# Convolution by pairs of output rows, from sums and differences of input rows and of kernel rows

## The chip, the cores and the metric

The kernel runs on the 8 NeuronCores of one Trainium2 chip, two images on each core, and no core waits for another. The metric is device time in microseconds, that of the slowest core. Below, PE is TensorE, DVE is VectorE, ACT is ScalarE, POOL is GpSimd and SP is SyncE.

## The reference, cut to what matters

```python
feat = unfold(x, 7, 7, stride 3, pad 3)            # x: (16, 128, 60, 108) -> 20 x 36 patches
h = einsum('blc,hc->blh', feat, W) + b             # a 7x7 convolution, 128 -> 128 channels, stride 3
h = h + attention(layernorm(h))                    # 8 heads, rotary positions, length 720
h = h + ffn_block(layernorm(h))                    # attention, layer norm, 8 experts, one per token
```

All of it is float32. The change is in the first line's convolution and in how the work behind it is started.

## The kernel before, in words

**The convolution.** For each of a core's two images there are two halves of ten output rows (360 positions). One half is summed in one PSUM bank (`CV` or `O`). Each of the 49 taps is one position of the 7x7 kernel: a 128x128 matrix of weights, times a strided window of the image. The products are fp32r; to keep float32's precision, image and weights are each split into a high part (rounded to fp32r) and a low part (the rest). `conv_tap` issues three products per tap: high by high, low weights by high image, high weights by low image. Two images, two halves, 49 taps and three products make 588 products of 360 columns.

The high parts are made by ACT (weights, and the first half's image) or DVE (`split_rows`, the other halves), and the low parts by DVE (`split_rows` L1099, `split_weights` L1105). POOL has no part in this. The rows come in chunks of 10 or 11 by SP's DMA queue, which also loads the constants.

**The work beside it.** The order of each engine's instructions is written by hand. `FIRST_AT` names the tap behind which PE issues each step of image 0's first chain: `mean`, `var`, the projections `q`, `qp`, `k`, `kp`, `v` (float32, 360 columns). DVE centres and turns them (`centre`, `turn`), POOL normalises (`normalise`) and makes rest parts (`rest`, `low`), ACT makes `high` and `middle`. From these parts SP stacks each head by six DMAs (`stack_heads`, 48 per image). PE waits for the stacked head in `maxima`, which multiplies queries by keys so that DVE can take a row maximum of each tile (`reduce_rows`, L1153). The 48 maxima of the first attention unit are issued between convolution taps from tap number 149 of 196 on (`MAX0_AT`); they go round a ring of six PSUM banks. POOL turns the maxima into bfloat16 parts (`row_max_parts`), and a long `memset` on POOL (`ones`) fills the stacks' rows of ones.

**Then the units.** Eight units (2 attentions, 2 images, 2 halves of the queries) of 12 steps follow. A step has four score products, their exponentials on ACT, the weighted sums on PE, and between them the maxima of the next unit and the chain of another image. The last stage sorts tokens by expert and runs the experts' tiles; the change leaves it as it is, but for when its constants are loaded.

## Time and profile before

| | us |
|---|---|
| median of 3 runs (514.08 to 515.92) | 515.03 |
| the profiled execution's own time | 514.68 |
| its span on the slowest core, first to last instruction | 512.9 |
| spans of the eight cores | 503.9 to 512.9 |
| PE busy | 461.3 |
| DVE busy | 313.4 |
| ACT busy | 276.4 |
| POOL busy | 136.4 |

The page gives busy time per engine; matmuls are pipelined, so that a single one shows a longer duration than the time until the next starts. What a stretch of the kernel is limited by is read from the waits and the order of time in that stretch.

### The profile page before, as it was taken

Reading aid. Unit: us, or ns where it says so; the run is one execution under the profiler, and the core shown is the slowest. Engines: PE = TensorE matmul, PEld = TensorE weight load, DVE = VectorE, ACT = ScalarE, POOL = GpSimd, SP = SyncE. Lnnn points to the kernel's source line nnn. Section 1 sums busy time; section 2 is a strip of 40 time slices with the busy share of each in tenths; the row PEclk is TensorE's granted clock in tenths of the full one; section 3 lists DMA queues with packets and bytes.
Section 4 is the critical chain, followed back from the end, with each engine's and each line's share of the span. In section 5 each row is a group of like instructions: output and inputs, shape, how many; then the busy total and the mean of one; then the engine's idle time right before and its main releaser. Section 6 shows DMA issues by size and latency. Waiting matters only on the chain. (4 is left out here: it accounts for less than half of the span.)

```text
span 512.9 us, 9721 instructions; the slowest of 8 cores (503.9 to 512.9 us)
## 1 busy us (share of the span) xinstructions
PE 461.3 (90%) x3026; PEld 312.8 (61%) x3026; DVE 313.4 (61%) x687; ACT 276.4 (54%) x682; POOL 136.4 (27%) x262
## 2 busy tenths in 40 slices
PE   4999999999997999999999999999999973669993
PEld 2999999998743444445445445454555431559993
DVE  3585509177686867877688678587886142243452
ACT  5400100101363886769877778877678871434661
POOL 3030201201342510324321235112212133044543
PEclk9999999999999999999999999999999996597998
DMA  7962701133000133400235000339700014324110
GB/s 196 272 206 86 193 1 47 32 72 73 2 1 2 39 69 72 121 1 5 60 74 141 23 1 20 72 73 195 147 7 3 1 29 106 109 65 96 36 36 27
DMA packets 22852, 36.01 MB, mean 70 GB/s; under 512 B 6091, under 2 KB 17260, under 8 KB 22738
## 3 DMA queue, kind: packets, MB, share of 16 engines
q1 hardware_dynamic: 21394, 32.30, 26.4%
q0 software_dynamic: 1408, 3.09, 2.1%
q8 instruction: 26, 0.43, 0.4%
q14 instruction: 24, 0.20, 0.1%
HBM read 23.44 MB, written 6.30 MB: 58 GB/s over the span
## 5 line engine op out<-in xcount | busy, mean ns | idle before, releaser
L1153 DVE TENSOR_REDUCE rm<-ring 120x1 f32<-120x360 f32 x384 | 184.0, 526 | 60.4 <-PE ring L605 56.5
L953 ACT ACTIVATE P<-ring 120x360 f32<-120x360 f32 x384 | 151.9, 476 | 41.7 <-PE ring L605 41.0
L605 PE MATMUL ring<-big 96*120 96x360 bf16 (+1 forms) x384 | 99.4, 327 | 2.8 <-ACT P L953 1.8
L605 PE MATMUL ring<-stack_second 96*120 96x360 bf16 (+1 forms) x384 | 97.8, 329 | 3.1 <-ACT P L953 1.9
L605 PEld LDWEIGHTS ring<-stack_second 96*120 96x120 bf16 (+1 forms) x384 | 47.7, 132 | 49.5 <-issue 31.2
L605 PEld LDWEIGHTS ring<-big 96*120 96x120 bf16 (+1 forms) x384 | 48.4, 132 | 40.9 <-issue 23.3
L605 PE MATMUL O<-x_parts,wch 128*128 128x360 f32 x196 | 59.8, 368 | 0.0
L1418 POOL CAST rmp<-rm 120x6 bf16<-120x6 f32 x96 | 20.3, 211 | 131.5 <-DVE rm L1162 109.7
L605 PE MATMUL CV<-x_parts,wch 128*128 128x360 f32 x196 | 52.8, 345 | 0.0
L605 PE MATMUL O<-P,v_second 120*32 120x360 f32 x384 | 39.0, 478 | 3.5 <-ACT P L953 3.5
L985 ACT ACTIVATE P<-ring,b 128x120 f32<-128x120 f32 x104 | 29.0, 364 | 22.4 <-PE ring L605 20.1
L605 PE MATMUL O<-P,v_first 120*32 120x360 f32 x384 | 39.0, 478 | 0.4 <-ACT P L953 0.4
L1517 POOL DMA_INDIRECT out<-y_rows,tile_rows x26 | 25.8, 994 | 49.2 <-DVE y_rows L1303 36.2
L605 PEld LDWEIGHTS O<-x_parts,wch 128*128 128x128 f32 x196 | 36.5, 190 | 2.0
L605 PEld LDWEIGHTS CV<-x_parts,wch 128*128 128x128 f32 x196 | 35.9, 190 | 0.6
L605 PE MATMUL ring<-sorted_tok,w_tile 128*128 128x120 f32 x208 | 30.3, 293 | 4.9 <-DVE w_tile L1290 4.9
L605 PE MATMUL O<-x_parts,wcl 128*128 128x360 f32 x98 | 33.1, 338 | 0.0
L605 PE MATMUL CV<-x_parts,wcl 128*128 128x360 f32 x98 | 33.1, 338 | 0.0
L945 ACT ACTIVATE big<-ring 32x360 bf16<-32x360 f32 x32 | 13.1, 455 | 34.5 <-PE ring L605 34.3
L605 PEld LDWEIGHTS ring<-sorted_tok,w_tile 128*128 128x128 f32 x208 | 27.8, 208 | 5.4 <-issue 5.4
L1429 POOL TENSOR_TENSOR nx<-xc,sq 128x360 f32<-128x360 f32 x11 | 11.3, 1027 | 69.9 <-ACT sq L910 69.6
L605 PE MATMUL ring<-w,P 128*120 x208 | 28.8, 284 | 0.8 <-ACT P L985 0.7
(147 smaller groups left out, 546.7 us busy)
## 6 DMA issues: line engine op xcount, KB each, us to landing
raw<-x SPq DMA_DIRECT2D x8, 594.0 KB, 5.2
big<-parts SPq DMA_DIRECT2D x96, 45.0 KB, 2.1
stack_second<-parts SPq DMA_DIRECT2D x96, 45.0 KB, 2.1
w<-c_w SPq DMA_DIRECT2D x16, 256.0 KB, 5.2
tile_rows<-sorted_rows SPq DMA_DIRECT2D x5, 483.8 KB, 7.8
sorted_rows<-c_empty SPq DMA_DIRECT2D x1, 1935.0 KB, 21.2
raw<-x SPq DMA_DIRECT2D x3, 540.0 KB, 3.7
big<-w_conv SPq DMA_DIRECT2D x2, 640.0 KB, 9.7
```

What stands on the lines that cost most here:

```text
L605: return nc.tensor.matmul(out_ap, lhsT, rhs, start=start, stop=stop, skip_group_check=True, **kw)
L945: nc.scalar.activation(stack[i][SROWS:C, 0, 2 * j + e, cols(qh)], half(use)[SROWS:C, :], ACT.Copy).then_inc(read[slot(use)], 1)
L953: nc.scalar.activation(P[n % NP][:, j % 2, :], half(use)[0:KB, :], ACT.Exp, scale=SCALE).then_inc(read[slot(use)], 1)
L985: last = nc.scalar.activation(hid[tile_no(g, t) % 2][:, f, :], bank(use)[:, f * SLOTS:(f + 1) * SLOTS], ACT.Gelu_apprx_tanh, bias=K["b1"][ ...
L1153: nc.vector.tensor_reduce(rm[u % 2][:, n // 2, n % 2:n % 2 + 1], half(use)[0:KB, :], AX.X, ALU.max).then_inc(read[slot(use)], 1)
L1418: nc.gpsimd.tensor_copy(part, whole).then_inc(rowmax_part, 1)
L1429: nc.gpsimd.tensor_tensor(nx[i][:, cols(hf)], xc[:, cols(hf)], sq[:, cols(hf)], ALU.mult).then_inc(n_ready, 1)
L1517: nc.gpsimd.indirect_dma_start(out[:, :], bass.IndirectOffsetOnAxis(ap=tile_rows[g][:, t, TOKEN:TOKEN + 1].bitcast(I32), axis=0), y_rows[n ...
```

## The change: what it does

Output rows 2r and 2r+1 are computed as a pair. Their input rows are three rows apart, so by rows modulo 3 the seven kernel rows fall into three phases: kernel rows 1 and 4, rows 2 and 5, and rows 0, 3 and 6. For a phase with two kernel rows, the four products of a pair of output rows are replaced by three: one of a difference of input rows with kernel row a, one of another difference with kernel row b, and one of an input row with the sum of both kernel rows. For the phase with three kernel rows, six are replaced by four, with kernel rows (0 + 6 + 3) / 2 and (0 + 6 - 3) / 2. That makes ten *kinds* (`KINDS`) of seven taps each in place of 14 row positions: 2 images, 10 kinds, 7 taps and 3 products are 420 products of 360 columns. They are summed in four banks per image; `fold` and `conv_rows` on DVE combine these into the output rows, and `shared_sum` on ACT adds the bias.

Each kind is prepared as a whole: ten rows of 114 columns (1140 elements per partition). Eight of the ten kinds of an image need `combine`, an addition or a subtraction of two sets of rows: POOL does it (`turn_rows`), except for the very first kind, which DVE does in two pieces. ACT makes the high part (`high_rows`), DVE the low part (`low_rows`). The parts have three buffers (`X_BUFFERS`), the combined rows two. Weights are 10 groups of 7x128 elements in place of 49 taps; two sums of groups are made by DVE (`add_weights`), three by POOL (`sum_weights`). The host lays `x` out by phases with the padding, so a load is one phase of one image (1.17 MB).

PE's taps now number 140 (`CONV_TAPS`), seven per kind. The chain of image 0 and the maxima move to other taps, 36 of unit 0's 48 maxima stay beside the convolution (in a ring of four banks), 12 go to the first two steps of unit 0, and unit 1's maxima in unit 0 begin two steps later. The constants of the last stage are loaded after the convolution.

Lines of the diff that only hold an engine's place are left out, as are the removed lines.

```diff
+KINDS = (
+    (1, 0, (1, -1), 0, 0), (1, 2, (1, -1), 1, 3), (1, 1, None, 2, 1),
+    (2, 0, (1, -1), 3, 0), (2, 2, (1, -1), 4, 3), (2, 1, None, 5, 1),
+    (0, 1, (2, 1), 6, 1), (0, 2, (1, -1), 7, 2), (0, 0, (2, -1), 8, 0), (0, 3, (1, -1), 9, 3),
+)
+NK = len(KINDS)
+LOAD_KINDS = ((0, 3), (3, 6), (6, NK))
+RAW_PHASES = (1, 2, 0)
...
+X_BUFFERS, T_BUFFERS = 3, 2
+KH_ORDER = (1, 4, 2, 5, 0, 3, 6)
...
-FIRST_AT = {"mean.0": 50, "var.0": 63, "q.0": 70, "qp.0": 70, "k.0": 70, "kp.0": 72, "v.0": 70, "mean.1": 104, "var.1": 115,
-            "q.1": 122, "qp.1": 122, "k.1": 122, "kp.1": 127, "v.1": 132}
-MAX0_AT, MAX0_TAPS = 149, 40
+FIRST_AT = {"mean.0": 73, "mean.1": 73, "var.0": 77, "var.1": 80, "q.0": 84, "qp.0": 84, "k.0": 84, "kp.0": 86,
+            "q.1": 89, "qp.1": 90, "k.1": 92, "kp.1": 93, "v.0": 96, "v.1": 98}
+MAX0_AT, MAX0_TAPS, MAX0_FIRST = 101, 30, 36
+EARLY_RING = 4
+OWN_STEPS = 2
-MAX_STEPS = ((0, 10), (1, 10))
+MAX_STEPS = ((OWN_STEPS, 10),) + ((1, 10), (0, 10)) * 4
...
+        def combine(eng, k, half=None):
+            _, _, first, (second, sign), _, _ = kind_of(k)
+            n = load_no(k)
+            return eng.tensor_tensor(turned_of(k, half), rows_from(n, k, first, half), rows_from(n, k, second, half),
+                                     ALU.add if sign > 0 else ALU.subtract)
...
+        W_SOURCE = ((0, 1.0), (1, 1.0), (0, 1.0), (2, 1.0), (3, 1.0), (2, 1.0), (1, 0.5), (0, 0.5), (4, 1.0), (6, 1.0))
...
+            load_rows(0, 0)
+            load_rows(0, 1)
             load_weights(0)
+            load_weights(1)
+            sp.wait_ge(first_in[1], 16)
+            load_rows(1)
+            sp.wait_ge(w_in[0], 16)
+            for g in range(2, KH):
+                load_weights(g)
+            load_rows(2)
...
+            for n in range(3, B * len(RAW_PHASES) - 1):
+                load_rows(n)
...
+            load_rows(B * len(RAW_PHASES) - 1)
             stack_heads(sp, 0, 0)
+            wait_kind(sp, LAST_KIND)
+            for name in TAIL_LOADS:
+                sp.dma_start(K[name][:], consts[name]).then_inc(tail_loaded, 16)
...
+            def conv_tap(k, kw):
+                m, _, _, _, w, acc = kind_of(k)
+                use = f"conv{m}.{acc}"
+                sums_to = half(use)
+                def product(weights, part, at, first=False, last=False):
+                    window = x_part(k, part)[:, :, at % STRIDE * XCOLS + at // STRIDE:at % STRIDE * XCOLS + at // STRIDE + WO]
+                    return mm(sums_to.rearrange("p (r w) -> p r w", w=WO), weights[:, KH * w + at, :], window,
+                              start=first, stop=last)
...
+                if kw == 0:
+                    pe.wait_ge(x_split, k + 1)
+                    if m == 0:
+                        pe.wait_ge(w_split, w + 1)
+                    if first_of_sum(k):
+                        free(use)
+                product(wch, 0, kw, first=(kw == 0 and first_of_sum(k)))
+                product(wcl, 0, kw)
+                last = product(wch, 1, kw, last=(kw == KH - 1 and last_of_sum(k)))
+                if kw == KH - 1:
+                    if last_of_sum(k):
+                        last.then_inc(full[slot(use)], 1)
+                    else:
+                        last.then_inc(kind_done, 1)
...
+            def high_rows(k):
+                if k >= X_BUFFERS:
+                    wait_kind(act, k - X_BUFFERS)
+                if kind_of(k)[3] is None:
+                    wait_rows(act, k)
+                elif k:
+                    act.wait_ge(x_turned, turned_no(k))
+                if k == 0:
+                    for half in range(2):
+                        act.wait_ge(first_turned, half + 1)
+                        last = nc.scalar.activation(x_part(k, 0, half), source(k, half), ACT.Copy)
+                else:
+                    last = nc.scalar.activation(x_part(k, 0), source(k), ACT.Copy)
+                last.then_inc(x_high, 1)
+            def high_weights(w):
+                g, scale = W_SOURCE[w]
+                if w in (2, 5):
+                    act.wait_ge(w_added, w // 3 + 1)
+                elif w in (6, 7):
+                    act.wait_ge(w_summed, w - 4)
+                else:
+                    act.wait_ge(w_in[g], 16)
+                nc.scalar.activation(wch[:, KH * w:KH * (w + 1), :], raw_group(g), ACT.Copy, scale=scale).then_inc(w_high, 1)
...
+            high_rows(0)
+            high_weights(0)
+            high_weights(1)
+            high_rows(1)
+            for k in range(2, NK):
+                high_weights(k)
+                high_rows(k)
+            shared_sum(0)
+            high_rows(10)
+            high_rows(11)
+            high_rows(12)
+            inverse_deviation(0, 0, 0)
+            inverse_deviation(0, 0, 1)
+            high_rows(13)
+            high_rows(14)
+            high(0, 0, 0)
+            high_rows(15)
+            middle(0, 0, 0)
+            high(0, 0, 1)
+            high_rows(16)
+            middle(0, 0, 1)
+            high_rows(17)
+            high_rows(18)
+            high_rows(19)
+            shared_sum(1)
+            for t in range(CONV_TAPS + 1):
...
+            def low_rows(k):
+                dve.wait_ge(x_high, k + 1)
+                if kind_of(k)[3] is None:
+                    wait_rows(dve, k)
+                elif k:
+                    dve.wait_ge(x_turned, turned_no(k))
+                nc.vector.tensor_tensor(x_part(k, 1), source(k), x_part(k, 0).bitcast(F32), ALU.subtract).then_inc(x_split, 1)
+            def low_weights(w):
+                g, scale = W_SOURCE[w]
+                lo, hi = (t[:, KH * w:KH * (w + 1), :] for t in (wcl, wch))
+                dve.wait_ge(w_high, w + 1)
+                nc.vector.scalar_tensor_tensor(lo, raw_group(g), scale, hi.bitcast(F32), ALU.mult, ALU.subtract).then_inc(w_split, 1)
+            def add_weights(g):
+                dve.wait_ge(w_in[g + 1], 16)
+                dve.wait_ge(w_split, g // 2 * 3 + 1)
+                nc.vector.tensor_tensor(raw_group(g), raw_group(g), raw_group(g + 1), ALU.add).then_inc(w_added, 1)
+            def fold(m):
+                shared, both = f"conv{m}.1", f"conv{m}.2"
+                if m:
+                    dve.wait_ge(rope_ready, 4 * m)
+                dve.wait_ge(read[slot(shared)], filled(shared))
+                dve.wait_ge(full[slot(both)], filled(both))
+                nc.vector.tensor_tensor(sq[:, HL:L], half(both), sq[:, 0:HL], ALU.add).then_inc(folded, 1)
+                nc.vector.tensor_tensor(xc[:, 0:HL], sq[:, 0:HL], half(both), ALU.subtract).then_inc(read[slot(both)], 1)
+            def conv_rows(m, odd):
+                use, both = f"conv{m}.{3 * odd}", f"conv{m}.2"
+                if odd:
+                    dve.wait_ge(read[slot(both)], filled(both))
+                else:
+                    dve.wait_ge(folded, m + 1)
+                dve.wait_ge(full[slot(use)], filled(use))
+                add = xc[:, 0:HL] if odd else sq[:, HL:L]
+                dst = hc[m][:, :].rearrange("p (r t w) -> p r t w", t=2, w=WO)[:, :, odd, :]
+                nc.vector.tensor_tensor(dst, half(use).rearrange("p (r w) -> p r w", w=WO),
+                                        add.rearrange("p (r w) -> p r w", w=WO), ALU.add).then_inc(read[slot(use)], 1)
...
+            for piece in range(2):
+                dve.wait_ge(first_in[piece], 16)
+                combine(nc.vector, 0, piece).then_inc(first_turned, 1)
+            low_rows(0)
+            low_weights(0)
+            low_weights(1)
+            low_rows(1)
+            add_weights(0)
+            for k in range(2, NK):
+                low_weights(k)
+                low_rows(k)
+                if k == 4:
+                    add_weights(2)
             dve.wait_ge(cleared, CLEARED)
+            low_rows(10)
             dve.wait_ge(first_loaded, FIRST_LOADED)
+            fold(0)
+            low_rows(11)
+            conv_rows(0, 0)
+            conv_rows(0, 1)
+            low_rows(12)
             centre(0, 0, 0)
+            centre(0, 0, 1)
+            normalise_last(0, 0, 0)
+            normalise_last(0, 0, 1)
+            low_rows(13)
             for hf in range(2):
+                for name in PIECES[:4]:
+                    turn(0, name, hf)
+                low_rows(14 + hf)
+            for hf in range(2):
+                values(0, 0, hf)
+            low_rows(16)
+            low_rows(17)
+            for n in range(MAX0_FIRST):
                 reduce_rows(0, n)
+                if n == 7:
+                    low_rows(18)
+                elif n == 15:
+                    low_rows(19)
+                elif n == 30:
+                    fold(1)
+            conv_rows(1, 0)
+            conv_rows(1, 1)
...
+            def turn_rows(k):
+                if turned_no(k) >= T_BUFFERS:
+                    user = next(n for n in range(k - 1, -1, -1) if kind_of(n)[3] is not None and turned_no(n) == turned_no(k) - T_BUFFERS)
+                    pool.wait_ge(x_split, user + 1)
+                wait_rows(pool, k)
+                if turned_no(k) > 1:
+                    pool.wait_ge(x_turned, turned_no(k) - 1)
+                combine(nc.gpsimd, k).then_inc(x_turned, 1)
+            def sum_weights():
+                for g in (4, 6):
+                    pool.wait_ge(w_in[g], 16)
+                pool.wait_ge(w_split, 3)
+                pool.wait_ge(x_turned, turned_no(4))
+                nc.gpsimd.tensor_tensor(raw_group(0), raw_group(4), raw_group(6), ALU.add).then_inc(w_summed, 1)
+                pool.wait_ge(w_in[5], 16)
+                pool.wait_ge(w_summed, 1)
+                nc.gpsimd.tensor_tensor(raw_group(1), raw_group(0), raw_group(5), ALU.add).then_inc(w_summed, 1)
+                pool.wait_ge(w_summed, 2)
+                nc.gpsimd.tensor_tensor(raw_group(0), raw_group(0), raw_group(5), ALU.subtract).then_inc(w_summed, 1)
             pool.wait_ge(cleared, CLEARED)
+            for k in (1, 3, 4):
+                turn_rows(k)
+            sum_weights()
+            pool.wait_ge(w_summed, 3)
+            for k in (6, 7, 8, 9):
+                turn_rows(k)
+            pool.wait_ge(w_split, NK)
             ones(0)
+            for k in (10, 11, 13, 14, 16, 17):
+                turn_rows(k)
+            rest(0, 0, 0)
+            rest(0, 0, 1)
+            low(0, 0, 0)
+            low(0, 0, 1)
+            pool.wait_ge(low_ready, 2)
+            turn_rows(18)
+            turn_rows(19)
+            for j in range(MAX0_FIRST // HEAD_MAXIMA):
                 row_max_parts(0, j)
+            wait_kind(pool, LAST_KIND)
```

## Rows read from the trace of the kernel before

**Rows 1.** The page's busy time, share of the span and instructions of each engine.
```profile
PE 461.3 (90%) x3026; PEld 312.8 (61%) x3026; DVE 313.4 (61%) x687; ACT 276.4 (54%) x682; POOL 136.4 (27%) x262
```

**Rows 2.** Busy time by stretch: length, engines, clock, DMA share, GB/s.
```profile
16.00:40.00 24.00, 24.00 (x139) 23.89 (x138) 16.05 (x10) 5.07 (x5) 4.89 (x1) 1.00 0.79 241
...
138.80:182.00 43.20, 38.44 (x250) 19.27 (x248) 31.67 (x70) 28.43 (x68) 17.67 (x28) 1.00 0.08 17
```

**Rows 3.** A group of the convolution's products on the page: busy us, mean ns, idle.
```profile
L605 PE MATMUL CV<-x_parts,wch 128*128 128x360 f32 x196 | 52.8, 345 | 0.0
```

**Rows 4.** Order of time, TensorE: first product, two later taps, the last product.
```profile
15.90 0.61 PE L605 MATMUL CV<-x_parts,wch 128*128 128x360 f32 x1
...
134.21 0.34 PE L605 MATMUL O<-x_parts,wcl 128*128 128x360 f32 x1
...
134.73 0.33 PE L605 MATMUL O<-x_parts,wcl 128*128 128x360 f32 x1
...
136.49 0.34 PE L605 MATMUL O<-x_parts,wch 128*128 128x360 f32 x1
```

**Rows 5.** Groups by shape, VectorE until 140 us: splits of weights, and a maximum.
```profile
L1105 DVE TENSOR_TENSOR wcl<-big,wch 128x1024 fp32r<-128x1024 f32 x2 | 2.5, 1226 | 3.4 <-ACT wch L1006 3.4
...
L1105 DVE TENSOR_TENSOR wcl<-qk,wch 128x1152 fp32r<-128x1152 f32 x1 | 1.4, 1359 | 0.0
```

**Rows 6.** Groups by shape, ScalarE until 140 us.
```profile
L1006 ACT ACTIVATE wch<-big 128x1024 fp32r<-128x1024 f32 x2 | 2.1, 1060 | 4.3 <-DMA big<-w_conv 4.3
...
L1006 ACT ACTIVATE wch<-qk 128x1152 fp32r<-128x1152 f32 x1 | 1.2, 1167 | 0.3 <-DMA qk<-w_conv 0.3
```

**Rows 7.** Groups by shape, GpSimd until 170 us.
```profile
L1435 POOL TENSOR_TENSOR qk<-qk,parts 128x720 f32<-128x720 f32 x4 | 6.2, 1558 | 25.1 <-ACT parts L934 25.1
L1402 POOL MEMSET big<- 32x5760 bf16 x1 | 4.9, 4892 | 21.8 <-DVE wcl L1105 21.8
```

**Rows 8.** The line of `normalise` on GpSimd: shortest, median, longest ns.
```profile
L1429 POOL TENSOR_TENSOR nx<-xc,sq x11: 944/955/1372, 52.5 to 407.6; 128x360 f32<-128x360 f32 x11
```

**Rows 9.** Order of time, slowest core, VectorE then GpSimd, near 52 us.
```profile
49.26 1.63 DVE L1099 TENSOR_TENSOR x_parts<-raw,x_parts 128x1080 fp32r<-128x1080 f32 x1
...
53.07 2.25 DVE L1099 TENSOR_TENSOR x_parts<-raw,x_parts 128x1080 fp32r<-128x1080 f32 x1
...
52.51 1.35 POOL L1429 TENSOR_TENSOR nx<-xc,sq 128x360 f32<-128x360 f32 x1 [20.81 <-ACT sq L910]
```

**Rows 10.** Order of time, slowest core, near 84 us: VectorE, then GpSimd.
```profile
82.72 1.80 DVE L1099 TENSOR_TENSOR x_parts<-raw,x_parts 128x1188 fp32r<-128x1188 f32 x1
...
83.95 1.37 POOL L1429 TENSOR_TENSOR nx<-xc,sq 128x360 f32<-128x360 f32 x1 [18.64 <-ACT sq L910]
```

**Rows 11.** Order of time, ScalarE at the start: first pieces of `x` and `w_conv`.
```profile
8.68 1.68 ACT L1003 ACTIVATE x_parts<-raw 128x1080 fp32r<-128x1080 f32 x1 [0.36 <-DMA raw<-x]
...
13.16 1.06 ACT L1006 ACTIVATE wch<-big 128x1024 fp32r<-128x1024 f32 x1 [0.69 <-DMA big<-w_conv]
```

**Rows 12.** Order of time, the head stacking: VectorE, SyncE's issues, VectorE.
```profile
92.03 0.53 DVE L1136 TENSOR_TENSOR qk<-xc,sq 128x360 f32<-128x360 f32 x1
...
95.99 31.23 SPq L540 DMA_DIRECT2D big<-parts  x48
...
103.67 0.53 DVE L1153 TENSOR_REDUCE rm<-ring 120x1 f32<-120x360 f32 x1 [8.51 <-PE ring L605]
```

**Rows 13.** The page's DMA issues: KB each, us from issue to landing.
```profile
big<-parts SPq DMA_DIRECT2D x96, 45.0 KB, 2.1
```

**Rows 14.** Order of time, TensorE: two projections of a half.
```profile
86.11 0.77 PE L605 MATMUL ring<-nx,q 128*128 128x360 f32 x2
...
86.72 0.46 PE L605 MATMUL ring<-nx,qp 128*128 128x360 f32 x1
```

**Rows 15.** TensorE behind a wait in the last stage, and the stretch after.
```profile
460.67 2.04 PE L605 MATMUL ring<-sorted_tok,w_tile 128*128 128x120 f32 x8 [3.83 <-DVE w_tile L1290]
...
462.00:463.00 1.00, 1.00 (x7) 1.00 (x6) 0.00 (x0) 0.16 (x1) 0.72 (x2) 0.50 1.02 198
```

More of the change, by code:

```diff
@@ L277, in step_uses @@
 def step_uses(u, s):
-    ahead, more = ([f"max{u + 1}.{n}" for n in some] for some in next_max(u, s))
-    rows = row_uses(*heads_in(u, s))
+    ahead, more = ([f"max{of}.{n}" for of, n in some] for some in next_max(u, s))
+    rows = [use for of, j in heads_in(u, s) for use in row_uses(of, [j])]
     order = ahead + (rows if s == 0 else [])
@@ L298, in slot_uses @@
     for i in range(B):
-        for half in range(2):
-            use(f"conv{i}.{half}", ("CV", "O")[half])
-    for t in range(2 * B * TAPS):
+        for n in range(SUMS):
+            use(f"conv{i}.{n}", (("T0", "T1", "T2", "T3"), ("CV", "T4", "T5", "O"))[i][n])
+    for t in range(CONV_TAPS):
         for step, n in first_chain(t):
@@ new lines, in rows_of, with turned_of, source, x_part @@
+        def rows_of(half):
+            return slice(0, HROWS) if half is None else slice(half * (HROWS // 2), (half + 1) * (HROWS // 2))
+        def turned_of(k, half=None):
+            return turned[:, turned_no(k) % T_BUFFERS, rows_of(half), :]
+        def source(k, half=None):
+            _, _, first, other, _, _ = kind_of(k)
+            return rows_from(load_no(k), k, first, half) if other is None else turned_of(k, half)
+        def x_part(k, part, half=None):
+            return x_parts[:, k % X_BUFFERS, part, rows_of(half), :]
@@ L474, in build, with wait_kind @@
+        def wait_kind(eng, k):
+            m, _, _, _, _, acc = kind_of(k)
+            use = f"conv{m}.{acc}"
+            if last_of_sum(k):
+                eng.wait_ge(full[slot(use)], filled(use))
+            else:
+                eng.wait_ge(kind_done, sum(not last_of_sum(n) for n in range(k + 1)))
         stack = [t[:, :].rearrange("p (s h n) -> p s h n", h=H, s=2) for t in (big, stack_second)]
@@ L874, in _ @@
                         scores(u, s, j)
-                        for n in more[j:j + 1]:
-                            maxima(u + 1, n)
+                        for of, n in more[j:j + 1]:
+                            maxima(of, n)
                         if j == 1:
```

358 lines of the change are left out of this document (161 added, 197 removed).

## The prediction

> **What bounds the kernel now.** I read the page first: PE is busy for 90% of the span, the others for 61% and less [rows 1]. Which engine sets the end of the stage that changes is then read from that stage. By stretches, PE shows 24.00 us of 24.00 at full granted clock while the convolution runs [rows 2], and the groups of its products have no idle time ahead of them [rows 3]. In order of time the first product starts at 15.90, the last ends at 136.83 (136.49 + 0.34), and a tap starts 0.52 us after the one before it [rows 4], so a product takes 0.173 us of PE (the 345 ns of rows 3 overlap). The stage is 120.9 us long and PE-bound throughout; DVE, ACT and POOL prepare operands with slack. Any product taken out of it is worth its full time, as long as the operands still come in time. That is the question here, since the change takes work from PE and gives work to the other three.
>
> **What is removed.** 168 products by 0.173 = 29.1 us. 12 of 48 maxima leave the stage too, of as many columns: 2.1 us. PE's work in the stage falls from 120.9 to 89.7 us, of which 20 kinds by 7 taps by 0.52 = 72.8 are products.
>
> **The start.** Before, half an image in three chunks, then weights, must arrive. ACT takes up the second chunk (1.16 MB in all so far) at 8.68 [rows 11], behind DMA. The new first load is 1.17 MB in two pieces, there at about 8.65. The second piece is combined by DVE (0.65), copied by ACT (0.65); the first weight group (0.46 MB, 1.63 MB in all) is there at about 10.2, as 1.71 MB had come by 10.3, when ACT took the third chunk. With 0.95 for its high part the first product starts at 11.2, 4.7 us earlier. PE's work alone would end at 11.2 + 89.7 = 100.9, 35.9 us earlier than now. The rest is what waits give back.
>
> **The price of an operand.** DVE makes a low part of 1140 elements in 1.35 us (1.36 for 1152) and of 896 in 1.10 (1.23 for 1024, about 1 ns per element) [rows 5]. ACT's high parts take 1.16 and 0.95 (1.17 for 1152, 1.06 for 1024) [rows 6]. POOL never ran `combine`. Its 720-element operation takes 1.56 [rows 7], its 360-element one 0.95 [rows 8]: a line through both gives 2.3 for 1140 and 1.85 for 896, growth in proportion to the 360-element row gives 3.0 and 2.4. I take 2.45 and 1.95, near the line, since the 720-element row is the nearest. The Trainium skill (GPSIMD Engine Reference, section 3.1) gives 4497 ns for an addition of 2048 elements; an estimate from that page is 2.5 us for 1140, and the sum would be the same.
>
> By engine each kind of image 0 costs ACT 2.1, DVE 2.45, POOL 2.45, against PE's 3.64 (7 x 0.52). Side by side they would keep up. But do POOL and DVE run side by side? Two meetings in the trace say no. A DVE subtraction that takes 1.63 us took 2.25 when it started at 53.07 inside a POOL operation that ran until 53.86, and that POOL operation, itself begun during a DVE copy, took 1.35 in place of 0.95 [rows 8, 9]. At 83.95 POOL started while a DVE subtraction ran until 84.52; it took 1.37, so it ended 0.80 after DVE [rows 10]. In each case the later one does its work (less 0.15 us) after the earlier one ends. So I add their times up for operations that read two tensors in SBUF: the low parts, the weight sums, `combine`.
>
> The Trainium skill (SBUF — State Buffer, "Who interferes with whom") has the same as a rule: a DVE instruction with two SBUF inputs and a GpSimd one that reads SBUF exclude each other, whoever starts first. The trace agrees in both orders (2.25 us for 1.63, 1.37 for 0.95). By the rule the sum would be the one I form below; if operations could overlap it would be that of the first rival.
>
> **Image 0 with the two added up.** Up to the last low part of kind 9, from 8.7 us on: DVE has half a `combine` (0.65), ten low parts of rows (13.5), ten of weights (11.0), two sums (2.2) = 27.35. POOL has seven `combine` (17.15) and three sums (5.85) = 23.0. Together 50.35, less about 18 handovers by 0.15 = 47.7: kind 9's operands are complete at about 56.4. Following each wait in program order gives 56.5, with products of kind k starting at 24.5 (k = 2, behind `add_weights` and two `combine`), 30.3, 36.5, 42.3 (k = 5), 46.0, 49.6, 54.1 and 57.8 (k = 9); kind 9 ends at 61.5. PE's own work would end at 11.2 + 36.4 = 47.6. So 13.9 us are given back; image 0 is still done long before it was.
>
> **Image 1.** PE's stalls, each with what is late. (a) POOL's `ones` (4.89 [rows 7]) waits for the last weight split and stands in POOL's queue ahead of kind 10: 55.3 + 4.9 + 2.45 for `combine` = 62.7, high part 64.0, low part behind the `combine` of kind 11 at 66.5. PE starts kind 10 at 66.6: 5.1 us. (b) `mean` at tap 73 needs `conv_rows`, which stand in DVE's queue behind the low part of kind 11, and that behind POOL again: 2.9. (c) `var`: 0.4. (d) The first maximum, tap 101. From tap 84 PE needs 18 taps by 0.52, eight projections by 0.61 [rows 14] and 1.5 for `v` = 15.8 us to get there. The last `turn` ends 11.5 us behind the start of tap 84 (ten taps and eight projections until `kp` at tap 93, then 1.4 on DVE); in the old trace 3.4 us pass from the end of that step (92.56) to the first head's DMA issue (95.99), six issues by 0.65 and 2.1 to landing follow (48 took 31.23) [rows 12, 13]: 9.4, so 20.9 at the best, a stall of 5.1. POOL's `rest` and `low` stand behind two `combine` and meet DVE's low parts; with that it is 8. (e) Low part 17 stands ahead of all maxima in DVE's queue, and needs a buffer that kind 14 frees at tap 104. PE's four banks are full behind tap 105: ACT 1.16, DVE 1.35, one reduction 0.53 [rows 12] and about 0.3 of signalling, less 0.7 of PE's work = 2.6. (f) Low part 18 stands behind maximum 7 and needs kind 15 (tap 111); maximum 12, right behind that tap, needs the bank of maximum 8: 3.2. (g) The same again with low part 19, tap 118: 3.2. Sum 25.4.
>
> **The sum.** The stage ends at 100.9 + 13.9 + 25.4 = 140.2, 3.4 later than 136.8. Unit 0 took 43.2 us, with DVE busy for 31.7 [rows 2]. It gets 12 maxima more: 2.1 us if only PE counts, 6.3 if DVE does (12 x 0.53). Most of its steps wait for image 1's chain, as before, while the last two now carry maxima that they did not; I take 2.5, nearer to PE's price since DVE has slack there. Nothing behind it changes; the late constants are needed from unit 2 on. Total +5.9: span 518.8. The profiled execution's time lay 1.8 above its span and 0.35 below the median of the runs, so 518.8 + 2.1 = 520.9, I say 521.
>
> What is unknown goes into this case's range. POOL's upper price adds 7 x 0.55 + 3 x 0.45 = 5.2 in image 0 and about 2 after it; its lower one takes 2 off. The waits of image 1 hang on each other; if arrivals shift, 3 us either way. 516 to 529.
>
> **Rivals.** *POOL and DVE overlap* (0.20): image 0 stalls 2.8 (the first three kinds and kind 6), image 1 18.5 (2.1, 1.7, 0, 6, 2.5, 3.1, 3.1): end at 122.2, 14.6 earlier, +2.5: 503. Against it stand rows 9 and 10; for it, that both were short meetings. *They exclude each other, but the waits of image 1 are half of what I read* (0.14): the stage ends at 127.5, -9.3 + 2.5: 508, up to 513. For it: 25 us of stalls is a lot of hand arithmetic, and an error in one shifts the rest. It decides from a sum of (a) to (g) below 18. *It cancels* (0.08): 515. *The clock falls* (0.06): behind a wait of 3.83 us in the last stage the granted clock stands at 0.50 (1.2 GHz), where eight products take 1.8 us in place of 1.0 [rows 15]; stalls (a) and (d) are longer. Mostly PE then waits anyway, but if neither is absorbed, each costs 3 to 4 us and the time is 528. *My forecast* has 0.52.
>
> **From these to the numbers.** A measurement of this kernel tells about 0.3%, 1.5 us, from no change. Faster: 0.20 + 0.14 = 0.34; same 0.08; slower 0.52 + 0.06 = 0.58. The range reaches down into the rivals and leaves out the lower half of the overlap case and the tails of the slow side: 504 to 528; the likeliest case's own is 516 to 529.
>
> **What the profile after would show.** First product near 11.2 us; a product still 0.17 apart; `combine` 2.45 where it runs alone and about 3.5 where it meets DVE; low parts stretched from 1.35 to over 3 us in image 0 (alone they show the overlap rival); idle time of PE in front of kinds 2 to 5 with DVE as releaser; 5 us before kind 10; PE waiting for SP's stacking at tap 101; last product near 140. I am wrong if low parts and `combine` lie on each other at their short durations, or if PE finds the first head stacked at tap 101.

## The result

The changed kernel takes 530.64 us (median of 4 runs, 527.59 to 532.59), against 515.47 us for the kernel before on the same chip (4 runs, 514.08 to 520.85): ratio 1.030, 95% interval 1.023 to 1.037. It is slower, as forecast, but by 15.2 us where 5.9 were forecast, and the time lies above the range's end of 528. The profiled execution took 527.59, the least of the four, with a span of 525.7 on its slowest core: 12.8 more than before. The account below is made on that execution and, unless said otherwise, on its slowest core. In some executions of any kernel here the cores of one die run at a lower granted clock; such times are left out of every ratio, and where too few others remain, the marks of undisturbed cores are read in place of a time.

The page after, first the busy time (answers to [rows 1]), then the granted clock in 40 slices, then the two groups that the change brought and a group of products (busy us, mean ns | idle before, answers to [rows 3, 5]):

```profile
PE 443.1 (84%) x2854; PEld 290.4 (55%) x2854; DVE 337.5 (64%) x704; ACT 295.5 (56%) x702; POOL 179.0 (34%) x270
...
PEclk9998999788999999999999999999999996588998
...
L675 PE MATMUL ring<-x_parts,wch 128*128 128x360 f32 x196 | 60.3, 380 | 8.3 <-DVE x_parts L1227 8.2
...
L516 POOL TENSOR_TENSOR turned<-raw 128x1140 f32<-128x1140 f32 x15 | 37.9, 2524 | 42.4 <-DVE x_parts L1227 29.2
L1227 DVE TENSOR_TENSOR x_parts<-turned,x_parts 128x1140 fp32r<-128x1140 f32 x16 | 34.4, 2148 | 27.2 <-ACT x_parts L1015 26.4
```

PE has 18 us less to do and the program is 13 us longer: PE now waits for the others in the convolution. The products' group, which had no idle time ahead of it, has 8.3 us; the same product shows 380 ns on the mean in place of 345; DVE's low part shows 2148 ns on the mean where it takes 1.33 alone.

Where TensorE stood idle until 150 us, by what it waited for (us in total, times, longest):

```profile
PE ring L675 <- DVE x_parts L1227: 8.2, 3, 3.5
PE ring L675 <- DVE rm L1311: 8.2, 3, 3.2
PE ring L675 <- DMA big<-parts: 7.3, 1, 7.3
PE CV L675 <- DVE x_parts L1227: 4.5, 1, 4.5
...
PE ring L675 <- DVE hc L1262: 1.1, 1, 1.1
```

and the places in order of time (start, us, and in brackets the idle time before it), which answer to [rows 4]; the last row is SyncE's stacking of heads, as in [rows 12]:

```profile
12.32 1.96 PE L675 MATMUL ring<-x_parts,wch 128*128 128x360 f32 x10
...
23.63 0.54 PE L675 MATMUL ring<-x_parts,wch 128*128 128x360 f32 x1 [3.49 <-DVE x_parts L1227]
...
41.10 0.67 PE L675 MATMUL ring<-x_parts,wch 128*128 128x360 f32 x1 [3.39 <-DVE x_parts L1227]
...
65.18 0.67 PE L675 MATMUL CV<-x_parts,wch 128*128 128x360 f32 x1 [4.46 <-DVE x_parts L1227]
...
100.98 0.55 PE L675 MATMUL ring<-big 96*120 96x360 bf16 x1 [7.28 <-DMA big<-parts]
...
117.38 0.33 PE L675 MATMUL ring<-big 96*120 96x360 bf16 x1 [3.16 <-DVE rm L1311]
...
141.34 0.33 PE L675 MATMUL O<-x_parts,wch 128*128 128x360 f32 x1
...
94.91 31.49 SPq L609 DMA_DIRECT2D big<-parts  x48
```

The span, cut at marks (first product, last product, first and last exponential of the units on ScalarE; before: 138.81 and 422.29), in us:

| | forecast | measured |
|---|---|---|
| first product | 11.2 | 12.3 |
| products of image 0 end | 61.5 | 60.7 |
| kind 10 starts | 66.6 | 65.2 |
| last product | 140.2 (+3.4) | 141.7 (+4.8) |
| last product to first exponential | +0 | 1.3 for 2.0 (-0.6) |
| unit 0, first exponential to unit 1's | +2.5 | 49.2 for 43.2 (+6.0) |
| units 1 to 7 | +0 | 242.1 for 240.3 (+1.8) |
| behind the last exponential | +0 | 91.4 for 90.6 (+0.8) |
| sum | +5.9 | +12.8 |

On this core, the stage that I worked through wait by wait came out within 1.5 us at every mark. Unit 0, which I priced in two sentences, took more than twice my price.

The other cores show what one core hides. The last product ends at 140.1 to 145.2 us on the eight cores, 142.7 on the mean (before: 136.5), and the granted clock of the stage is 0.82 to 0.91 (before: 1.00 on every core); core 7, the slowest of all by its last stage, has the 0.91. Unit 0 takes 49.2 to 50.5 us (before: 43.2 on every core), unit 1 35.4 to 35.5 (before: 33.9 to 34.0). The mean span grew by 14.9 us (522.8 for 507.9), nearer to the 15.2 of the medians than core 7's 12.8.

**Do DVE and POOL exclude each other?** In order of time, VectorE then GpSimd, near 45 us (answers to [rows 9, 10]):

```profile
41.97 1.34 DVE L1227 TENSOR_TENSOR x_parts<-turned,x_parts 128x1140 fp32r<-128x1140 f32 x1
43.23 1.08 DVE L1234 SCALAR_TENSOR_TENSOR wcl<-big,wch 128x896 fp32r<-128x896 f32 x1
44.23 3.79 DVE L1227 TENSOR_TENSOR x_parts<-turned,x_parts 128x1140 fp32r<-128x1140 f32 x1
...
53.67 1.33 DVE L1227 TENSOR_TENSOR x_parts<-turned,x_parts 128x1140 fp32r<-128x1140 f32 x1
...
65.49 0.51 DVE L1250 TENSOR_TENSOR xc<-sq,ring 128x360 f32<-128x360 f32 x1
...
43.68 3.14 POOL L516 TENSOR_TENSOR turned<-raw 128x1140 f32<-128x1140 f32 x1 [4.84 <-DVE x_parts L1227]
...
59.36 2.22 POOL L516 TENSOR_TENSOR turned<-raw 128x1140 f32<-128x1140 f32 x1 [0.47 <-POOL big L1579]
...
65.50 2.22 POOL L516 TENSOR_TENSOR turned<-raw 128x1140 f32<-128x1140 f32 x1 [1.57 <-DVE x_parts L1227]
```

POOL's `combine` begins at 43.68 while DVE splits weights until 44.31, and takes 3.14; from 44.31 on that is 2.51, a little over the 2.22 it takes alone. It ends at 46.82. The low part, on record from 44.23, ends at 48.02: 1.20 us behind POOL's end, its own 1.34 less about 0.14. Each waits for the other in turn. A DVE subtraction with one operand in SBUF and one in a PSUM bank (`ring`) is not held: it takes 0.51 inside a `combine` that takes its 2.22.

**The granted clock** was 1.00 throughout this stage before ([rows 2] has a stretch). After, behind three of the waits (length, busy time of PE, PEld, DVE, ACT, POOL, then the clock), and for unit 0, which answers to the second of [rows 2]:

```profile
40.00:44.00 4.00, 2.90 (x10) 2.90 (x11) 4.00 (x4) 3.44 (x4) 0.32 (x1) 0.61 0.18 39
64.00:68.00 4.00, 2.82 (x9) 2.82 (x10) 4.00 (x4) 2.21 (x2) 2.22 (x1) 0.59 0.00 0
100.00:104.00 4.00, 3.02 (x10) 2.85 (x11) 0.00 (x0) 0.00 (x0) 1.22 (x1) 0.50 0.36 74
143.00:192.30 49.30, 41.90 (x263) 21.46 (x267) 38.27 (x85) 29.27 (x68) 18.35 (x30) 1.00 0.15 31
```

Behind the waits of 3.4, 4.5 and 7.3 us the clock is down, in the third row at 0.50, the 1.2 GHz level, throughout.

**Unit 0 by its steps.** Its twelve steps in four stretches, cut at the first exponential of steps 0, 3, 6 and 10; the rows show the first, second and last stretch, before, then after:

```profile
138.81:147.89 9.08, 8.16 (x48) 4.25 (x47) 7.73 (x18) 5.83 (x15) 5.12 (x2) 1.00 0.01 2
147.89:164.31 16.42, 13.77 (x78) 6.95 (x77) 12.36 (x26) 8.15 (x19) 4.95 (x13) 1.00 0.01 2
...
178.10:181.98 3.88, 3.70 (x39) 1.76 (x38) 0.20 (x1) 3.83 (x10) 0.96 (x5) 1.00 0.39 77
```
```profile
143.01:153.99 10.98, 9.66 (x54) 5.17 (x55) 9.33 (x21) 6.23 (x15) 5.65 (x3) 1.00 0.31 66
153.99:172.49 18.50, 13.68 (x79) 7.02 (x78) 12.61 (x27) 8.29 (x18) 4.90 (x13) 1.00 0.00 1
...
186.17:192.19 6.02, 5.97 (x47) 2.84 (x48) 5.44 (x13) 3.98 (x10) 0.81 (x5) 1.00 0.34 73
```

The first three steps are 1.9 us longer, the next three 2.1, the last two 2.1, and the four between them 0.1 shorter.

### The profile page after: what moved, and what is told of

It is laid out like the page before. It is cut to its first block, busy times and chain, and to the rows that moved or that the text cites. A ratio compares the mean times of both kernels' runs of the same rounds, so it can differ in the third digit from the quotient of the medians.

```text
span 525.7 us, 9521 instructions; the slowest of 8 cores (520.1 to 525.7 us)
## 1 busy us (share of the span) xinstructions
PE 443.1 (84%) x2854; PEld 290.4 (55%) x2854; DVE 337.5 (64%) x704; ACT 295.5 (56%) x702; POOL 179.0 (34%) x270
## 4 chain that ended last, share of the span: by engine, by line
PE 28%; issue 6%; ACT 5%; SPq 5%; DVE 5%; POOL 3%; another core or an unknown queue 1%; DMA 1%; ACTq 0%; DVEq 0%; POOLq 0%
PE ring L675 15%; PE CV L675 6%; PE O L675 6%; SPq L609 5%; ACT P L1078 3%; DVE rm L1311 2%; POOL out L1745 1%; DMA stack_second<-parts 1%; DVE tok_rows L1353 1%; DVE sums L1325 1%; PE CV L868 1%; ACT P L1110 0%; POOL rmp L1595 0%; ACT qk L1047 0%
## 5 line engine op out<-in xcount | busy, mean ns | idle before, releaser
L675 PE MATMUL ring<-big 128*120 128x360 bf16 (+1 forms) x384 | 101.1, 333 | 19.6 <-DVE rm L1311 8.7
L675 PEld LDWEIGHTS ring<-big 128*120 128x120 bf16 (+1 forms) x384 | 49.2, 134 | 60.9 <-issue 28.1
L675 PE MATMUL ring<-x_parts,wch 128*128 128x360 f32 x196 | 60.3, 380 | 8.3 <-DVE x_parts L1227 8.2
L1595 POOL CAST rmp<-rm 120x6 bf16<-120x6 f32 x96 | 20.3, 212 | 130.7 <-DVE rm L1320 100.2
L516 POOL TENSOR_TENSOR turned<-raw 128x1140 f32<-128x1140 f32 x15 | 37.9, 2524 | 42.4 <-DVE x_parts L1227 29.2
L1227 DVE TENSOR_TENSOR x_parts<-turned,x_parts 128x1140 fp32r<-128x1140 f32 x16 | 34.4, 2148 | 27.2 <-ACT x_parts L1015 26.4
L675 PEld LDWEIGHTS ring<-x_parts,wch 128*128 128x128 f32 x196 | 39.6, 209 | 11.4 <-DVE x_parts L1227 9.5
L1745 POOL DMA_INDIRECT out<-y_rows,tile_rows x26 | 25.8, 994 | 49.5 <-DVE y_rows L1461 35.5
L1015 ACT ACTIVATE x_parts<-turned 128x1140 fp32r<-128x1140 f32 x15 | 17.1, 1149 | 41.3 <-POOL turned L516 16.1
L675 PE MATMUL ring<-x_parts,wcl 128*128 128x360 f32 x98 | 34.1, 358 | 0.0
L675 PEld LDWEIGHTS ring<-w,P 128*120 128x120 f32 x208 | 26.1, 193 | 1.5 <-issue 1.5
L1458 DVE TENSOR_TENSOR y_rows<-ring,b 120x128 f32<-120x128 f32 x26 | 7.6, 292 | 29.6 <-PE ring L675 23.3
```

The source lines that it names most:

```text
L516: return eng.tensor_tensor(turned_of(k, half), rows_from(n, k, first, half), rows_from(n, k, second, half), ALU.add if sign > 0 else ALU.s ...
L675: return nc.tensor.matmul(out_ap, lhsT, rhs, start=start, stop=stop, skip_group_check=True, **kw)
L1015: last = nc.scalar.activation(x_part(k, 0), source(k), ACT.Copy)
L1227: nc.vector.tensor_tensor(x_part(k, 1), source(k), x_part(k, 0).bitcast(F32), ALU.subtract).then_inc(x_split, 1)
L1458: nc.vector.tensor_tensor(out_rows[:].unsqueeze(1), bank(use)[0:SLOTS, 0:C].unsqueeze(1), K["b2"][:, bass.ds(picked[g, t], 1), :], ALU.add ...
L1595: nc.gpsimd.tensor_copy(part, whole).then_inc(rowmax_part, 1)
```

## The experiments

All start from the changed kernel unless said otherwise. They share their runs of the kernel before by groups: 515.95 us for the first four, 516.17 for the next three, 517.17 for the last two.

**POOL only writes.** To part exclusion from overlap, POOL's `combine` and its three weight sums become memsets of the same tiles, of about the same length (2.00 us). The values of those kinds are left out.

```
-    combine(nc.gpsimd, k).then_inc(x_turned, 1)
+    nc.gpsimd.memset(turned_of(k).bitcast(BF16), 0.0).then_inc(x_turned, 1)
```

> From the changed kernel, with GpSimd's combinations of rows and its three sums of weights replaced by memsets of the same tiles (so the values of those kinds are left out, and GpSimd reads nothing of SBUF there; about 2.0 us each in place of 2.2 alone). Exclusion theory (GpSimd and VectorE operations that read two tensors each in SBUF wait for each other): low parts shrink from 2.1 to 3.8 us back to 1.33 each, the last low part of image 0 ends near 43 in place of 55.0, kind 9 near 51 in place of about 60, and the convolution stage ends some 9 to 12 us earlier; time about 517. Rival (GpSimd is late by its own queue and length, no exclusion): only 0.2 to 0.5 us per operation is saved, low parts keep their lengths, time at most 4 us less.

511.82 us (8 runs, 507.87 to 516.37), ratio 0.990 (0.985 to 0.995). The last product ends at 124.05, 17.6 us earlier, where 9 to 12 were expected. VectorE, then GpSimd:

```profile
32.73 1.35 DVE L1227 TENSOR_TENSOR x_parts<-turned,x_parts 128x1140 fp32r<-128x1140 f32 x1 [2.60 <-ACT x_parts L1015]
...
35.00 1.34 DVE L1227 TENSOR_TENSOR x_parts<-turned,x_parts 128x1140 fp32r<-128x1140 f32 x1
...
34.42 2.00 POOL L1640 MEMSET turned<- 128x2280 bf16 x1 [0.82 <-DVE x_parts L1227]
```

A low part that lies wholly inside a POOL memset (35.00 to 36.34 in 34.42 to 36.42) takes 1.34. So it is not a busy POOL that holds DVE; with the reads of SBUF gone, the holding is gone. Kind 9's operands are complete at 41.3 instead of 55.0. The size is an upper bound, as a memset is 0.2 us shorter than `combine` too; it takes in image 1's combinations. From the last product to the last exponential it still takes 292.5 us (292.6 in the changed kernel, 285.5 before): whatever lengthens the units has nothing to do with the operands.

**The combinations on DVE.** The same question with the work kept: image 0's `combine` and weight sums go to VectorE, in the order of the kinds.

```
+    def turn_here(k):
+        ...
+        combine(nc.vector, k).then_inc(x_turned, 1)
...
-    for k in (1, 3, 4):
-        turn_rows(k)
-    sum_weights()
```

> From the changed kernel, with image 0's combinations and weight sums moved from GpSimd to VectorE (1.33 and 1.08 us each there). Exclusion theory: the pair's added time falls from 50.4 to about 40 us, image 0's last low part ends near 48.5 in place of 55.0, kind 10 starts near 58 in place of 65.2, time 6 to 8 us less. Rival (VectorE is the engine that is short in image 0, since it shows 4.00 us busy of 4.00 there): 12.6 us more work on it makes image 0 end 5 us or more later, time up by as much.

Its two times (521.59 and 538.98) decide nothing; the profile does (core 6, the slowest). The low parts take 1.34, the last of kind 9 ends at 47.6 instead of 55.0, kind 10 starts at 57.9, and the last product ends at 135.43, 6.2 us earlier (7.7 on the mean of the eight cores). From it to the last exponential that core takes 296.9 us in place of 292.6; the other seven take 291.9 to 293.9, so it isn't a general effect of the edit. Some 3 us of it lie in unit 5, and core 2 of the run before shows the same (296.9); the cause is open. DVE does one engine's share more and is done sooner: the two engines together were never worth two.

**`ones` later.** Step (a): POOL's memset of 4.89 us goes behind image 1's combinations.

```
-            pool.wait_ge(x_turned, turned_no(9))
-            hold(pool)
-            ones(0)
...
+            ones(0)
```

> From the changed kernel, with GpSimd's 4.9 us memset of the rows of ones moved from ahead of image 1's first combination to behind the last. Theory: the wait ahead of kind 10 (4.5 us in the trace, 60.7 to 65.2) goes to 0 to 1, the rest of the stage moves up with it, time 4 us less and the granted clock no longer falls at 64 us. Rival: the wait only moves on to mean or to the first head's stacking (the chain behind it is the bound), time within 1.5 us.

527.85 us (2 runs), ratio 1.026 (1.000 to 1.051), too wide to tell from the changed kernel's 1.030. In the profile the wait of 4.46 us ahead of kind 10 is gone, and the last product ends at 139.21, 2.5 us earlier. This core understates the edit: ahead of the edit, its wait for kind 5 has 5.30 us instead of 3.39, which none of the other seven cores shows (3.4 at most; I have no cause for it). On the mean of the eight cores the last product ends at 137.3 instead of 142.7, 5.4 us earlier, for a wait that was 3.2 to 4.9 us. `mean` gives some back (1.72 us of waiting instead of 1.13).

**Low parts 17 to 19 later.** Steps (e) to (g): each goes behind the maxima that PE can still issue (4, 12 and 20), so that reading a bank doesn't stand behind a low part whose buffer isn't free.

```
-            low_rows(17)
             for n in range(MAX0_FIRST):
                 reduce_rows(0, n)
-                if n == 7:
+                if n == 4:
+                    low_rows(17)
+                elif n == 12:
                     low_rows(18)
-                elif n == 15:
+                elif n == 20:
                     low_rows(19)
```

> From the changed kernel, with the low parts 17, 18 and 19 placed behind maxima 4, 12 and 20 in VectorE's order, in place of ahead of all, behind 7 and behind 15. Theory: the three waits of TensorE for a bank of the ring (8.2 us together in the trace) go, the stage ends 6 to 8 us earlier. Rival: SyncE's stacking of heads (3.94 us per head of six maxima) takes the place as what maxima wait for, and 3 us or less are won.

519.03 us (5 runs, 515.58 to 521.94), ratio 1.007 (1.000 to 1.014). The waits of TensorE until 133 us:

```profile
PE ring L675 <- DMA big<-parts: 7.3, 1, 7.3
PE ring L675 <- DVE x_parts L1227: 6.7, 3, 3.4
PE CV L675 <- DVE x_parts L1227: 3.5, 1, 3.5
...
PE ring L675 <- DVE rm L1311: 0.7, 3, 0.3
```

The waits for DVE's maxima fall from 8.2 us to 0.7, and the last product ends at 132.09, 9.6 us earlier (11.5 on the mean of the cores). Three lines of order in one queue carry most of what the change lost. The wait for the head stacking stays at 7.3.

**The first maximum later.** Step (d): the 36 maxima start at tap 113 instead of 101, low parts 17 and 18 ahead of them, 19 behind maximum 8.

```
-MAX0_AT, MAX0_TAPS, MAX0_FIRST = 101, 30, 36
+MAX0_AT, MAX0_TAPS, MAX0_FIRST = 113, 27, 36
```

> The changed kernel, with the first of the 36 early maxima at tap 113 instead of 101 (in 27 taps), the low parts of kinds 17 and 18 ahead of the maxima and that of kind 19 behind maximum 8. My prediction's steps d to g: low parts behind maxima that wait for the head stacking hold PE. If so the last product ends at 124 to 130 us instead of 141.7, and the time is 515 to 520 us, or better than the kernel with low parts moved behind maxima 4, 12 and 20 (132.1 us). Rival: the pace is SP's stacking alone, 8 stacked heads from a fixed point; then the waits only move behind the last low part and the first exponential does not come earlier than in that kernel (about 133 us).

525.28 us over five runs, from 515.35 to 540.07: no ratio comes out of these. Its profile has the last product at 124.19 and the first exponential at 129.16 on core 7. The wait for the stacking falls from 7.3 to 2.3 us, that for maxima is 1.9. Against the kernel above, the last product comes 7.9 us earlier but the first exponential only 4.3 (129.2 against 133.4): 5 us now pass between the two, where it was 1.3. The stalls were real. That the first exponential could come no earlier than 133 is refuted, and what fills the 5 us isn't the stacking either. In order of time:

```profile
120.90 4.45 DVE L1311 TENSOR_REDUCE rm<-ring 120x1 f32<-120x360 f32 x8 [0.42 <-PE ring L675]
...
127.59 0.49 PE L675 MATMUL ring<-minus,rmp 120*32 120x120 bf16 x6 [2.68 <-POOL rmp L1594]
```

DVE takes its last maximum until 125.35, joins it at 125.49, POOL makes its parts in five small operations until 127.54 (`row_max_parts`), and PE, which has waited 2.68 us for them, goes on.

**All maxima back in the convolution.** Unit 0's price: the kernel with the low parts later, with all 48 maxima early, as before the change, and none left for unit 0. Unit 1's maxima also begin in the first step of unit 0 again, two of them at once (`AHEAD`), and the low parts of kinds 17 to 19 stand behind maxima 6, 15 and 25. So the edit takes back the 12 maxima and the two steps' delay of unit 1's together.

```
-MAX0_AT, MAX0_TAPS, MAX0_FIRST = 101, 30, 36
+MAX0_AT, MAX0_TAPS, MAX0_FIRST = 101, 38, 48
...
-MAX_STEPS = ((OWN_STEPS, 10),) + ((1, 10), (0, 10)) * 4
+MAX_STEPS = ((0, 10),) + ((1, 10), (0, 10)) * 4
```

> The changed kernel, with all 48 maxima of the first unit back in the convolution (from tap 101, in 38 taps instead of 36 of them in 30), none left for the unit itself, and the low parts of kinds 17, 18 and 19 behind maxima 6, 15 and 25 so that the ring can pass. It is to be read against the kernel with the low parts later, which still leaves 12 maxima to the first unit (last product 132.1 us, from there to the last exponential 294.6 us). The 12-maxima theory: the 7 us that the units are longer than before (292.6 against 285.5) come from the 12 maxima that now lie in unit 0; with them gone the stretch from the last product to the last exponential is 285 to 288 us. The convolution ends later for it, up to 8 us (two more heads, 3.94 us each of SP's stacking). Rival, the starts: the stretch is longer because the units begin with the ring, the stack and the first exponentials in another order, or because the clock is lower; then it stays at 291 us or more.

517.71 us (4 runs), ratio 1.001 (0.993 to 1.008). Unit 0 by windows, in the kernel with 12 maxima in it and then in this one:

```profile
133.40:184.00 50.60, 43.36 (x263) 22.42 (x267) 38.46 (x85) 29.37 (x68) 18.42 (x30) 0.97 0.15 30
```
```profile
139.50:185.20 45.70, 41.02 (x253) 20.94 (x253) 32.56 (x72) 29.17 (x68) 18.16 (x29) 0.96 0.12 28
```

By the exponentials themselves unit 0 falls from 50.4 to 45.3 us, and from the first to the last exponential it is 286.4 instead of 293.2 us; by the marks I had put on record, from the last product, 290.4 instead of 294.6, between the two theories' figures, because the first exponential now comes 4.0 behind the last product instead of 1.3. DVE has 5.9 us less to do in unit 0, PE 2.3, the time is 5.1 shorter. By steps, eleven of the twelve take again what they took before the change, to 0.02 us; the last two take 3.88 us together. The first takes 3.59 in place of 1.42, at a granted clock of 0.54 (first row; the second is the kernel before):

```profile
139.54:143.13 3.59, 3.59 (x12) 2.46 (x12) 2.19 (x6) 1.88 (x5) 3.44 (x2) 0.54 0.61 155
```
```profile
138.81:140.23 1.42, 1.42 (x9) 0.79 (x8) 1.28 (x4) 1.42 (x5) 1.42 (x1) 1.00 0.04 12
```

Just ahead of it TensorE waited 2.18 us for POOL's parts of the last row maxima. The maxima cost the convolution 6.1 (first exponential 139.5 against 133.4). So for this kernel the move was neutral: what unit 0 loses, the stage keeps.

**Three edits together.** Image 0's combinations on DVE (the weight sums behind kind 5), `ones` late, the first maximum at tap 113.

```
-MAX0_AT, MAX0_TAPS, MAX0_FIRST = 101, 30, 36
+MAX0_AT, MAX0_TAPS, MAX0_FIRST = 113, 27, 36
...
+                if k == 5:
+                    sum_here()
+                    turn_here(6)
+                    turn_here(7)
+                if k in (6, 7):
+                    turn_here(k + 2)
```

> The changed kernel with three edits: image 0's row combinations and the three weight sums on VectorE (its low parts are then 1.34 us instead of up to 3.8), the memset of the ones column behind them, and the first maximum at tap 113. If the three holds are what they seem and independent, the last product ends at 141.7 - 6.2 - 2.5 - 14 = about 119 us (110 to 122), and the time is 505 us (497 to 510): faster than both kernels. Rival: removing one uncovers the next (the head stacking, the images' loads), so that the sum of the single gains is not reached and the time is 513 or more; second rival: the units after it grow by what the stage gives (they went from 292.6 to 296.9 us with the combinations alone).

506.87 us (5 runs), ratio 0.982 (0.972 to 0.992): faster than both kernels. The last product ends at 114.48, below the 119 expected, and the waits until then are

```profile
PE ring L675 <- DVE x_parts L1227: 3.6, 1, 3.6
PE ring L675 <- DVE rm L1331: 2.4, 1, 2.4
PE ring L675 <- DMA big<-parts: 2.3, 1, 2.3
PE ring L675 <- DVE hc L1282: 1.9, 1, 1.9
```

about 10 us instead of 29.6 in the changed kernel (core 5). The time is 2 us above the figure, since the first exponential comes only at 119.3, 4.8 behind the last product, and unit 0 still takes 49.8 (49.2 to 51.7 on the eight cores). A second time, beside the kernel below:

> The kernel with the three edits together a second time, beside the one with the maxima moved back on the same chip: 506 us again (504 to 510) by every theory, with the first exponential near 119 us.

508.69 us (5 runs), ratio 0.984 (0.977 to 0.992).

**The three edits, and all maxima in the convolution** (from tap 105, in 35 taps).

```
-MAX0_AT, MAX0_TAPS, MAX0_FIRST = 113, 27, 36
+MAX0_AT, MAX0_TAPS, MAX0_FIRST = 105, 35, 48
```

> The kernel with the three edits together (506.9 us; last product 114.5, first exponential 119.3, last 410.8), with all 48 maxima of the first unit in the convolution (from tap 105, in 35 taps), none left for the unit itself. The 12-maxima theory, read from the pair before (first to last exponential 293.2 us with 12 maxima in the unit, 286.4 without): the units fall from 291.5 to about 285 us here as well. The price is the head stacking: it ends two heads later (7.9 us) unless it starts earlier, so the first exponential comes at 121 to 127 us. Sum 500 to 508. Rival: the gain of the units is given back in full by the stacking, as it was for the single edit (515 to 520 us with either), and the time is that of the three edits, 505 to 509.

The six times (513.08 to 528.22) decide nothing; I compare cores 4, 6 and 7, whose mean clock was 0.949 to 0.958 in both profiles. There the first exponential starts at 125.6 to 126.7 (three edits alone: 118.2 to 122.1), and from it to the last exponential it takes 285.7 to 286.3 us (292.5 to 293.6). Unit 0 takes 44.8, 45.2 and 44.8 us on these cores, for 51.6, 50.5 and 50.5 with the three edits alone; before the change it took 43.2. The last exponential ends at 411.4 to 413.0, against 411.9 to 415.0. The gain in the units is there again, 6.4 to 7.3 us, and 3.6 to 8.5, some 6 on the mean, are paid ahead of them.

## Why the prediction was right in direction and wrong in size

**The start** came at 12.3 instead of 11.2, 1.1 off.

**Exclusion of DVE and POOL** was read rightly from two short meetings in [rows 9, 10], and the overlap rival (503 us) is refuted by the low parts of 3.79 beside 1.34, and by the memset run. The Trainium skill (SBUF — State Buffer, "Who interferes with whom") has it that a DVE instruction with two SBUF inputs contends only with a GpSimd one that reads SBUF; the trace agrees on both sides of that (3.79 us against a `combine`, 1.34 inside a memset; 0.51 inside a `combine` for a subtraction with one operand in SBUF). The price of `combine`, 2.45, was high by a tenth (2.16 to 2.22 alone). Kind 9's operands were complete at 55.0 (56.5 forecast).

**Waits and the clock: two errors that cancelled.** For image 0 I had 13.9 us of waits behind a PE at full clock. There were 8.2, but PE needed 48.4 - 8.2 = 40.2 us for work of 36.4. In image 1, behind the start of kind 10, (b) was 1.1 (forecast 2.9), (c) 0.3 (0.4), (d) 7.3 (8), (e) to (g) 8.2 (9.0): 16.9 in place of 20.3. But PE's work between them took 76.5 - 16.9 = 59.6 us in place of 53.3. Over the stage that is 29.6 us of waits for 39.3, and 10.1 us more of work than at full clock. I had the falling clock as a rival with 0.06 and let it act behind two waits; the rows show it in image 0 also (0.61 behind the 3.39 us). So a second step failed, the clock that the sum put at nothing ("Mostly PE then waits anyway"). Two errors of some 10 us each, 9.7 us too much waiting and 10.1 of slower work at nothing, left 1.5 us on this core: the sum was right by luck. On the others less cancelled. With 26.5 to 29.9 us of waits at a clock of 0.82 to 0.89 on those, the stage ended at 142.7 on the mean of the eight, 2.5 behind the forecast. I took the slower work from the sums above; no run changed the clock alone. Kind 10 (5.1 forecast, 4.5 measured) and the low parts behind maxima were shown by taking them away: the stage gave back 2.5 and 9.6 us on the slowest core, 5.4 and 11.5 on the mean.

**Unit 0 is the step that failed.** "Most of its steps wait for image 1's chain ... I take 2.5, nearer to PE's price since DVE has slack there." It cost 6.0. DVE's busy time in it rose from 31.67 to 38.27 us, by 6.6; PE's by 3.5. The total is near the upper bound of my own range (6.3, from 12 x 0.53), but the steps show that the nearness is partly chance. In the first three steps, where DVE was already busy for 7.73 of 9.08 us, it has 1.6 us more to do and they are 1.9 longer. In the last two, DVE had 0.20 of 3.88 us to do and now has 5.44 of 6.02, since unit 1's maxima come two steps later: 5.2 us more work lengthen them by 2.1. The three steps 3 to 5 are 2.1 longer with hardly more work for DVE (12.6 us for 12.4); there PE waits 4.8 us for results of image 1's chain in place of 2.7. The 73% that [rows 2] show for DVE are a mean over the unit, made of 85% in its first steps and 5% in its last. I took that mean for slack. Both pairs of experiments take this back: 5.1 us in the first (45.3 for 50.4), 5.3 to 6.8 in the second, core by core. They undo the 12 maxima and the delay of unit 1's maxima at once, so which of the two costs how much is not shown.

**What I had at zero** adds up to 2.0: units 1 to 7 by 1.8, the last stage by 0.8, less 0.6 ahead of the first exponential. Unit 1 alone has 1.5 of it, on every core, and 1.0 of that goes with the maxima moved back (34.4 us). The last stage differs more between the cores of one kernel (82.8 to 90.6 us before, 82.7 to 91.4 after) than by the 0.8. With all maxima moved back, the exponentials still take 286.4 us in place of before's 283.5. Of these 2.9, 2.2 are the first step of unit 0 at the lower clock; the cause of the rest stays open.

**The median** is 3.0 us above the profiled execution, where before it was 0.8; the four runs spread over 5.0 us. A forecast from this span would have missed that. The eight cores of the profiled execution already end the stage 5.1 us apart (2.9 before), with clocks from 0.82 to 0.91; that this is why the kernel varies more was not tested.

In sum, of the 6.9 us that the span was missed by on this core, 3.5 are unit 0, 2.0 what I had at zero, and 1.4 the stage. On the mean of the cores it is 9.0: 3.9, 2.3 and 2.8.

## What to carry to other kernels

Price work that is moved into another stage step by step, at the very places where it will stand: a busy share of 73% over the stage was 85% in some steps and 5% in others here, and neither its mean nor the full duration of the work says what each step will take. Before you split element-wise work over VectorE and GpSimd, look for two of their operations that meet and read SBUF: here the later one was stretched by the whole of the other, the split saved nothing, and with all of it on the faster engine the operands were complete 7.4 us earlier. In a queue that frees buffers for TensorE, let nothing stand that waits for TensorE's own later progress: three lines of order were worth 9.6 us of the stage here, and 8.6 of the profiled execution. Read a stage on every core before you call its forecast right: the slowest core by the span was one of the least slowed in this stage.

## What the runs showed of the hardware

- A GpSimd memset of 128 x 2280 bf16 takes 2.00 us and doesn't hold a DVE subtraction inside it (1.34), while a GpSimd addition of 128 x 1140 f32 does, fully, less about 0.14 us.
- A DVE subtraction with only one of its two operands in SBUF (128 x 360, the other in PSUM) takes 0.51 us inside such an addition, which keeps its 2.22.
- The exclusion goes in chains: a `combine` caught behind DVE takes 3.14 and then holds DVE's next, 3.79.
- Six waits of 3.1 to 7.3 us, with four shorter ones, brought TensorE's granted clock to 0.50 to 0.61 in the stretches shown and to 0.91 over the stage, which by the sums above cost 10.1 us of slower work besides the 29.6 of waiting. On the other cores 26.5 to 29.9 us of waits went with 0.82 to 0.89. With some 9 to 10 us of waits (the three edits together) the clock was 0.93 to 0.97.
